# One block for all stages of an attention and mixture-of-experts layer, with the scatters moved

### What is the reference?

```
# x: (4, 1024, 128) f32; 16 heads of 8; 160 experts, top 8, inner width 64
k, q, v = x @ Wk.T, x @ Wq.T, x @ Wv.T              # split into heads
k, q = layernorm(k) * kg + kb, layernorm(q) * qg + qb
dot = (q * s) @ (k * s).T, masked above the diagonal # s = 128 ** -0.25
x = layernorm(x + softmax(dot) @ v @ Wo.T + bo)
p = sigmoid(x @ router.T + bias)
w, idx = top_k(p, 8);  w = 2.5 * w / sum(w)
routed = sum over k of w[k] * (silu(x @ w_gate[idx[k]].T) @ w_down[idx[k]].T)
out = layernorm(x + routed + silu(x @ gs.T) @ ds.T)
```

### What does the change do?

One block takes the place of the three. What the barriers held is now waited for by semaphore: GpSimd and ScalarE wait for the last projected chunk and its stores, TensorE for the banks of the projection to be read, and in `finish` TensorE and ScalarE for the last scaled attention output. `part` and `guard` of the projection and `prob` of the attention are allocated first in their stages. The first unit of a batch has three scatters ahead of its root, not seven; the last unit has all 26 places, not eight; and the 16 scatters between the gathers of tiles 2 and 3 are issued ahead of the first gather.

```diff
+        block = ctx.enter_context(nc.Block())        # in build; those of the three stages go
 ...
-                for k in K_SCATTER[:8] if (b, g) == (BATCH - 1, GROUPS - 1) else K_SCATTER:
+                for k in K_SCATTER if g else (*K_SCATTER[:3], *K_SCATTER[7:]):
 ...
+            pool.wait_ge(*projected.done)             # attend, GpSimd
 ...
+            act.wait_ge(*projected.done)              # attend, ScalarE
+            for stored, count in projected.stored:
+                act.wait_ge(stored, count)
+            act.wait_ge(*projected.guards)
 ...
+            pe.wait_ge(marks.made, marks.MADE)        # attend, TensorE
+            pe.wait_ge(*projected.qk_taken)
+            pe.wait_ge(*projected.v_taken)
 ...
-        LEFT = 16
 ...
-            for n in range(route.scatters + 6, TILES * TOPK - LEFT):
+            for n in range(route.scatters + 6, TILES * TOPK):
                 route.scatter(pool, n)
 ...
-                if t == 3:
-                    for n in range(TILES * TOPK - LEFT, TILES * TOPK):
-                        route.scatter(pool, n)
 ...
+            act.wait_ge(*attended)                    # finish, ScalarE
+            for b in range(BATCH):
+                act.wait_ge(m.cleared[b], 16 * (GROUPS + 1))
 ...
+            pe.wait_ge(*attended)                     # finish, TensorE
```

More of the change, by code:

```diff
@@ L3 @@
 from contextlib import ExitStack
+from dataclasses import dataclass
 F32 = mybir.dt.float32
@@ L123, in build, with project @@
             marks = Marks(sem, asb)
-            qk_stored = project(nc, asb, sem, loads, x, (Wq, Wk, Wv, Wo), bo, (qg, qb, kg, kb), rw, eb, wgs, wds, consts,
+            projected = project(nc, block, asb, sem, loads, x, (Wq, Wk, Wv, Wo), bo, (qg, qb, kg, kb), rw, eb, wgs, wds, consts,
                     cst, wT, rwT, sgT, sdT, bo_row, eb_row, gb, v_all, q6, k6, qk_dram, marks)
             route = Route(nc, passed, moe, cst, wT, rwT, bo_row, eb_row, o_ring, x)
-            attend(nc, sem, passed, loads, qk_stored, cst, v_all, q6, k6, o_ring, route, weights, marks)
-        finish(nc, sem, passed, cst, sgT, sdT, o_ring, moe, route, weights, out)
-def project(nc, asb, sem, loads, x, weights, bo, gains, rw, eb, wgs, wds, consts,
+            attended = attend(nc, block, sem, passed, loads, projected, cst, v_all, q6, k6, o_ring, route, weights, marks)
+        finish(nc, block, sem, passed, attended, cst, sgT, sdT, o_ring, moe, route, weights, out)
+def project(nc, block, asb, sem, loads, x, weights, bo, gains, rw, eb, wgs, wds, consts,
             cst, wT, rwT, sgT, sdT, bo_row, eb_row, gb, v_all, q6, k6, qk_dram, marks):
@@ L141, in ps @@
             return ctx.enter_context(nc.psum_tensor(name, shape, dt))
+        part = [sb(f"part{k}", [P, 2, PARTS, CH], BF16) for k in range(2)]
+        guard = sb("guard", [P, 2, CH], BF16)
         w_nat = sb("w_nat", [P, 4, P])
@@ L156, in project @@
         rest = sb("rest", [P, 2, CH])
-        part = [sb(f"part{k}", [P, 2, PARTS, CH], BF16) for k in range(2)]
-        guard = sb("guard", [P, 2, CH], BF16)
         eps = sb("eps", [P, 1])
@@ L207, in staggered @@
                 step(None, chunk(c - 1), chunk(c - 2))
-        block = ctx.enter_context(nc.Block())
         @block.sync
@@ L423, in _ @@
             staggered(pe, step)
-    return [(part_stored[k], 16 * STORES * (BATCH + 1)) for k in range(CPB)]
+    stored = [(part_stored[k], 16 * STORES * (BATCH + 1)) for k in range(CPB)]
+    return Projected(stored, (guard_stored, 16 * 2 * CHUNKS), (qn_ready, QK_FREE + CHUNKS), (v_kept, FREE + CHUNKS),
+                     (part3_ready, FREE + CHUNKS))
+@dataclass
+class Projected:
+    stored: list
+    guards: tuple
+    qk_taken: tuple
+    v_taken: tuple
+    done: tuple
 class Marks:
@@ L949, in weigh, with attend @@
         dve.wait_ge(m.weights_worked, 5)
-def attend(nc, sem, passed, loads, qk_stored, cst, v_all, q6, k6, o_ring, route, weights, marks):
+def attend(nc, block, sem, passed, loads, projected, cst, v_all, q6, k6, o_ring, route, weights, marks):
     ctx = ExitStack()
@@ L962, in ps @@
             return ctx.enter_context(nc.psum_tensor(name, shape, dt))
+        prob = sb("prob", [P, PROBS, CH])
         v_now = [sb(f"v_now{n}", [P, KT, (GH - 1) * VW + VPAD]) for n in range(2)]
-        prob = sb("prob", [P, PROBS, CH])
         oT = [sb(f"oT{n}", [P, CH]) for n in range(CPB)]
@@ L1149, in _ @@
             sp.wait_ge(zeros_ready, 1)
-            for stored, count in qk_stored:
+            for stored, count in projected.stored:
                 sp.wait_ge(stored, count)
@@ L1270, in batch @@
                     keep_o(u, 1)
+            act.wait_ge(*projected.done)
+            for stored, count in projected.stored:
+                act.wait_ge(stored, count)
+            act.wait_ge(*projected.guards)
             for half in range(2):
@@ L1507, in _ @@
             turn_o(1)
+    return o_scaled, 2 * UNITS
 def apart(eng, passed):
@@ L1529, in start, with finish @@
                 sp.dma_start(dst[HALF * e:HALF * e + HROWS, :, :], rows[:, GH * g + e:GH * (g + 1):2, bass.ds(b * SEQ, SEQ)]).then_inc(self.done[g], 16)
-def finish(nc, sem, passed, cst, sgT, sdT, o_ring, m, route, weights, out):
+def finish(nc, block, sem, passed, attended, cst, sgT, sdT, o_ring, m, route, weights, out):
     ctx = ExitStack()
```

### Where does the old version spend its time?

One profiled execution on the slowest core, in us unless ns is written; L12 is line 12 of the kernel. 1 busy time (PEld: TensorE's weight loads), 2 busy tenths in 40 slices (PEclk: granted clock), 3 DMA queues, 4 the chain that ended last, 5 costly groups with the idle time before them and its releaser, 6 DMA issues. The chain is left out here.

```text
span 1204.2 us, 32574 instructions
## 1 busy us (share of the span) xinstructions
PE 952.3 (79%) x11601; PEld 562.9 (47%) x11601; DVE 839.8 (70%) x2582; ACT 708.1 (59%) x1540; POOL 575.4 (48%) x621
## 2 busy tenths in 40 slices
PE   6739999999999899998999877898848888786000
PEld 3423444454444444444443365676636666565000
DVE  1879887878898688886886064766837787787323
ACT  3730676766657466575666667787837687686000
POOL 5111000000047720467305377773777787777775
PEclk9975899999999899998998999999969899999555
DMA  4691133343314432145432188898958888898121
GB/s 143 226 308 54 70 111 111 120 137 119 109 44 166 175 135 96 57 153 183 138 122 90 63 219 222 281 316 268 317 163 267 282 287 286 276 301 272 54 61 53
DMA packets 152826, 206.34 MB, mean 171 GB/s; under 512 B 44790, under 2 KB 76252, under 8 KB 152668
## 3 DMA queue, kind: packets, MB, share of 16 engines
q1 hardware_dynamic: 132680, 164.75, 41.6%
q0 software_dynamic: 17792, 37.78, 10.4%
q10 hardware_dynamic: 2196, 1.75, 0.5%
HBM read 89.64 MB, written 114.30 MB: 169 GB/s over the span
## 5 line engine op out<-in xcount | busy, mean ns | idle before, releaser
L1287 DVE TENSOR_REDUCE top<-ps_top 128x1 f32<-128x512 f32 (+1 forms) x512 | 305.8, 650 | 59.2 <-PE ps_top L1398 40.9
L1234 ACT ACTIVATE prob<-ps_s 128x512 f32<-128x512 f32 (+1 forms) x512 | 261.6, 576 | 134.8 <-PE ps_s L1420 48.6
L654 POOL DMA_INDIRECT expert_in<-x_ring,idx x256 | 253.2, 989 | 146.3 <-issue 75.7
L1730 POOL DMA_INDIRECT rows<-expert_in,idx x256 | 255.9, 1000 | 92.8 <-issue 74.8
L1398 PE MATMUL ps_top<-k,q 56*128 56x512 bf16 (+3 forms) x768 | 233.6, 350 | 28.0 <-DVEq L1368 16.5
L1862 DVE TENSOR_SCALAR late<-w_all 128x192 f32 x954 | 198.8, 276 | 66.7 <-issue 45.4
L1416 PE MATMUL ps_s<-q,k 56*128 56x512 bf16 (+3 forms) x768 | 212.9, 338 | 6.6 <-ACT prob L1234 3.6
L1433 PE MATMUL ps_o<-prob,v_now 128*32 128x512 f32 (+3 forms) x1536 | 170.2, 516 | 3.6 <-ACT prob L1234 3.1
L1172 POOL COPY v_now<-v_all 128x288 f32<-128x288 f32 x14 | 6.0, 429 | 271.2 <-PE ps_o L1433 271.2
L2031 PE MATMUL bank<-late 128*64 128x64 f32 x2304 | 102.5, 233 | 36.2 <-DVE late L1862 32.0
L1416 PEld LDWEIGHTS ps_s<-q,k 56*128 56x128 bf16 x768 | 64.3, 94 | 142.5 <-ACT prob L1234 58.7
(11 more groups left out here) (228 smaller groups left out, 1464.8 us busy)
## 6 DMA issues: line engine op xcount, KB each, us to landing
expert_in<-zeros SPq DMA_DIRECT2D x16, 2304.0 KB, 11.0
xg<-expert_in SPq DMA_DIRECT2D x144, 256.0 KB
expert_in<-y SPq DMA_DIRECT2D x144, 256.0 KB
q<-q_split SPq DMA_DIRECT2D x32, 224.0 KB
k<-k_split SPq DMA_DIRECT2D x32, 224.0 KB
expert_in<-x_ring,idx POOLq DMA_INDIRECT x256
rows<-expert_in,idx POOLq DMA_INDIRECT x256
q_split<-part SPq DMA_DIRECT2D x8, 384.0 KB, 3.9
```

Source lines behind the costliest of these rows:

```text
L654: pool.indirect_dma_start(m.xs[c // CPB], bass.IndirectOffsetOnAxis(ap=m.idx[:, t, k:k + 1], axis=0), m.x1_ring[:, c % (2 * CPB), t % CT, ...
L1234: act.activation(prob[:, slot + heads[0], 0:n], bank[:, 0:n], ACT.Exp).then_inc(prob_ready, 1)
L1287: nc.vector.reduce_max(top[:, heads[0], cols[0]:cols[0] + 1], scored, AX.X).then_inc(top_taken, 1)
L1730: pool.indirect_dma_start(rows[t % 3][:, k, :], None, m.ys[t // KT], bass.IndirectOffsetOnAxis(ap=m.idx[:, t, k:k + 1], axis=0)).then_inc( ...
```

### What were the times without the change?

| | before |
|---|---|
| time, median of three | 1210.85 us (1210.57 to 1211.28) |
| profiled execution, its span | 1205.97 us, 1204.2 us |
| busy TensorE, VectorE, ScalarE, GpSimd | 952.3, 839.8, 708.1, 575.4 us |
| chain that ended last, largest entries | GpSimd gathers L1730 11%; transfer of expert inputs 4%; VectorE weight staging L1862 3% |
| scatters L654, 256 | 253.2 us busy |
| gathers L1730, 256 | 255.9 us busy |
| granted TensorE clock, mean | 0.905 |

### Did it help?

Change in run time: -2.8%.

The changed kernel took 1176.99 us (median of four, 1172.39 to 1179.38) where the kernel before took 1210.71 us: ratio 0.9722, 95% interval 0.9688 to 0.9756. The forecast was 1182 us, between 1174 and 1191 us. The profiled execution, the fastest of the four, took 1172.39 us, with a span of 1170.6 us, 33.6 us under the span before.

The account below looks back on a forecast made before the run. From 828 us on, GpSimd's queue of gathers was taken to set the end. Terms 19 (scatters), 4 and 0.5 (boundaries) and 5 (roots) sum to 28.5 us: 1210.85 - 28.5 = 1182.3 us, forecast 1182, between 1174 and 1191 us.

Parts of the forecast that it names:

- sixteen scatters: Scatters between GpSimd's gathers, 859.49 to 881.68 us: they take 22.2 us, fit its idle time before the first gather; 19 us counted.
- The deduction: Expert steps may not keep up with the faster gathers everywhere, so 19 of the scatters' 22.2 us were counted.
- the roots: Three scatters, not seven, ahead of a batch's first root bring it forward about 5 us; 7.7 us of VectorE waits removable, 5 counted.
- rings of banks: TensorE waits where VectorE waits for roots, but these rings absorb part, so 5 of 7.7 us were counted.
- The first boundary: Start of the attention, bounded by VectorE: TensorE, no longer waiting for the barrier, can have scores ready; 4 us off.
- The second boundary: Its barrier held TensorE for under a microsecond; 0.5 us counted.
- the two roots behind the attention: VectorE's waits of 1.48 and 1.70 us, behind the attention, were to stay; 3.2 of 10.9 us not counted as removable.
- The forecast way to a slower time: Scatters ahead of the gathers wait for the last batch's indices, delaying the first gather over 22.2 us: about 1215 us; slower 0.02.

### Why was the prediction right, and which of its terms was too small?

**The main cause: sixteen scatters left GpSimd's last queue.** The prediction said that from its first gather on GpSimd sets the end, that the scatters took 22.2 us there, and counted 19 us. The queue from first to last gather fell from 365.2 to 344.2 us, 21.0 of the 33.6 us by which the span fell, and VectorE's waits for gathered rows fell by 22.6 us. With these scatters alone put back, the queue was 17.8 us longer and the kernel took 1190.5 us, 13.5 us more than after the change. The deduction, for expert steps that might not keep up, was not needed: after the change no gather waited for expert outputs but the first. The scatters did fit ahead of the first gather, which still stood behind 18.63 us of idle time; the last attention unit's places for them matter there, as with eight places in it and not 26 that idle time was gone.

**The term that was too small: the roots, 5 us counted, 11.9 us measured.** A root is the small operation of GpSimd, the variance's power of -0.5, for which VectorE's layer norm waits. The prediction had the order of events: seven scatters ahead of a batch's first root hold it back by four issues too many, VectorE waits 7.7 us in two places, and the change removes it. It then took a part off, for rings of banks that would absorb it. Nothing was absorbed: the two attention units lost more than their waits. They took 24.30 and 22.87 us before and 17.66 us each after, which is 6.64 and 5.21 us for waits of 3.87 and 3.88 us. What was missing is TensorE's clock. TensorE stood idle for 4.97 us during each wait and then worked at 1.2 and not 2.4 GHz: in batch 2 42 matmuls in 5 us, where 72 went through after the change. With seven scatters ahead put back alone, the units took 6.31 and 6.60 us more and the kernel 1188.4 us. With five ahead both waits were 1.34 us; where the clock fell the unit lost 3.83 us, where it stayed 1.42 us. The Trainium skill, "TensorE: Matmul & The Clock Gate", section "Why this matters for your kernels", says that a long enough idle gap between bursts of matmuls brings the array back to its lower clock; the falls behind the gaps of 4.97 us agree. With five ahead TensorE was idle for 2.43 and 2.44 us, and the clock fell behind the first gap alone.

**The first boundary: 4 us counted, 3.7 us measured, for a partly wrong reason.** VectorE's idle time fell from 4.05 to 0.21 us, and with the blocks apart again it was 4.39 us. The prediction had TensorE make scores ahead, once no barrier held it. It could not run ahead: its first score matmul came at 82.57 us, after 12.35 us of waiting for VectorE, which hands out the free banks in its own queue behind the projection. It was still in time for all but 0.21 us. The second boundary, counted at 0.5 us, can't be told apart from what follows.

**What the prediction had wrong: the last batch's roots, and a loss behind the attention.** It said that the waits of 1.48 and 1.70 us for the two roots behind the attention stay. The first rose to 4.73 us, as 18 more scatters now stand ahead of that root in the last unit; with eight places in it and not 26 the wait was 1.49 us again. The first expert step followed the attention's end by 63.4 us where it had been 59.4 us, and 1.9 of these 4.0 us came back by the first gather. Of the 4.0 us, 3.0 lie ahead of the operation that waits for the root and 1.0 behind it. In all eight profiles that operation came 7.0 to 7.4 us and its wait behind the attention's end, so the later root accounts for the 3.0 us. That it costs the kernel as much is not shown by whole times: with eight places the root came 3.2 us sooner, but TensorE's clock from there to the first step was 0.92 and not 0.97 on average, 2.4 us were lost again, and the times of the two kernels don't differ (1175.3 and 1173.8 us). What lowered the clock there stays open.

So the sum of 28.5 us was 5.1 us short: 2.0 us too little on the gathers and 6.9 us on the roots, less 0.3 us on the first boundary and 3.4 us for the loss behind the attention and small differences. That the forecast came out this near is in part luck, as the missing clock and the missing loss offset each other. The forecast way to a slower time, scatters that push the first gather back, did not come.

### What carries over to other kernels?

Where one in-order queue sets the end, its rows can be added up: what can be issued in its idle time ahead of that stretch comes off the end nearly whole, here 21 of 22 us between the first and the last gather. A short wait beside a full TensorE is to be priced at more than its own length if TensorE runs dry in it: here 3.9 us of waiting cost 5 to 7 us, since TensorE worked at half clock behind it. In an in-order queue a small operation that others wait for belongs ahead of the bulk transfers that nobody waits for yet; the change did so for two roots and did the opposite to the last batch's.

### What did the runs show of the hardware that was not expected?

The same wait brought the clock down or did not, in one execution: with five scatters ahead of the root, not three, TensorE was busy for 2.37 of 4.80 us in one batch and in the other, idle for 2.43 and 2.44 us at the end of that, and the granted clock of the 5 us that followed was 0.50 and 1.00. Falls also came and went where nothing had changed. From 320 to 330 us the kernel with five ahead had this (columns: stretch, its length, busy us and instructions of TensorE, its weight loads, VectorE, ScalarE and GpSimd, then the granted TensorE clock, the DMA share and GB/s):

```profile
320.00:325.00 5.00, 4.78 (x25) 1.80 (x26) 4.66 (x12) 1.21 (x3) 0.00 (x0) 0.52 1.02 381
325.00:330.00 5.00, 5.00 (x39) 2.59 (x35) 0.69 (x1) 1.41 (x3) 0.00 (x0) 0.50 0.35 135
```

and the changed kernel, with the same instructions there, this:

```profile
320.00:325.00 5.00, 4.23 (x38) 1.98 (x39) 4.83 (x13) 2.11 (x6) 0.00 (x0) 1.00 1.00 336
325.00:330.00 5.00, 5.00 (x73) 2.83 (x73) 3.88 (x9) 3.46 (x8) 0.00 (x0) 1.00 0.63 245
```

39 matmuls against 73 in the same 5 us, with the first about 1 us further on in the program. TensorE's idle gap ahead of this stretch's scores was 0.77 us in both. Two profiles of the changed kernel had spans of 1170.6 and 1166.2 us at mean clocks of 0.919 and 0.926. So single times of this kernel differ by several us for a reason that these runs don't show, and small changes to it are read from the units of the trace sooner than from whole times.
